# GF, the forward mask and small softplus tensors in a PSUM bank, with new instruction lists on four engines

### What does this kernel compute?

```python
# scan layer (applied in down-projected width 128; 4 heads of 64, 16 states, 7 taps)
zxbcdt = u @ in_w.T
z, xBC, dt2 = ...                                   # 256, 288 and 8 columns
dt_fw = softplus(dt2[..., :NH] + dt_bias)
dt_bw = softplus(flip(dt2[..., NH:], 1) + dt_bias)
xBC = silu(causal_conv(xBC, conv_w, conv_b))        # xs, B, C
A = -exp(A_log)
y_fw = scan(x4, dt_fw, A, B, C); y_bw = flip(scan(flip(x4), dt_bw, A, flip(B), flip(C)))
y = shifted(y_fw) + shifted(y_bw)
y = y + xs * repeat(xs @ fcD_w.T + D, 64)
yz = y * silu(z)
y = yz * rsqrt(mean(yz ** 2) + 1e-05) * norm_w
return y @ out_w.T
# then: h = x_mid + alpha * x_mid + (1 - alpha) * h;  x = x_init + h @ w_up.T + b_up
# routed layer, 8 experts of rank 16, 15 router columns
base_out = x @ base_W.T + base_b
probs = softmax(x @ router_W.T + router_b)
topk_p, topk_i = top_k(probs, 8)
h = x @ A; lora = ((h * w) @ B) * SCALING           # w: top probabilities by mapped expert
```

### Which lines change?

GF, a copy of the mask m_lt, a copy of minus A, and the rows sp_z, sp_q and sp_u of the softplus move into free columns of bank `bY`. The GpSimd clearing of GF goes; VectorE clears its first column and copies the two constants ahead of the loop. `grams` and `project_out` wait for the last readers of the bank. All four engines get a new order of steps.

```diff
@@ -104,7 +104,6 @@
         T = sb("T", [P, 2, HID])
         HB = sb("HB", [P, 2, HID])
         Mt = sb("Mt", [P, 2 * NH, CS])
-        GF = sb("GF", [P, 2, CS])
         GB = sb("GB", [P, 2, CS])
         U = sb("U", [P, 2, 2, P])
         XTC = sb("XTC", [P, 2, 2, 2, CS])
@@ -241,7 +240,6 @@
                     pool.memset(row_sel[row:row + 1, :].bitcast(F32), 1.0).then_inc(s_sel, 1)
                     pool.wait_ge(s_sel, 4 + k)
                 pool.memset(half_neg[:, :], -0.5)
-                pool.memset(GF[:, :, :], 0.0)
                 pool.memset(GB[:, :, :], 0.0)
                 pool.memset(U[:, :, :, :], 0.0)
 
@@ -524,7 +522,7 @@
         YT = NF
         XD = sb("XD", [P, 2 * NH, HD])
         GT = sb("GT", [P, P])
-        SP16 = {n: sb("sp_" + n, [P, 2, 2, NH]) for n in ("x", "a", "u", "z", "w", "p", "dt", "aa")}
+        SP16 = {n: sb("sp_" + n, [P, 2, 2, NH]) for n in ("x", "a", "w", "z", "p", "dt")}
         DD = sb("DD", [P, 2 * NH])
         SSQ = sb("SSQ", [P, 2])
         MS = sb("MS", [P, 2])
@@ -552,6 +550,13 @@
         bT = banks[4]
         bX, bY, bZ = banks[5], banks[6], banks[7]
         FC0 = 4 * CS + 16
+        GF0 = FC0 + 2 * NH
+        GF = bY[:, GF0:GF0 + 2 * CS].rearrange("p (a t) -> p a t", a=2)
+        lt_keep = bY[:, GF0 + 2 * CS:GF0 + 3 * CS]
+        DT0 = GF0 + 3 * CS
+        dt_raw = bY[:, 4 * CS:FC0].rearrange("p (a d h) -> p d a h", a=2, d=2)
+        sp_z, sp_q, sp_u = (bY[:, c:c + 4 * NH].rearrange("p (d a h) -> p d a h", d=2, a=2) for c in (4 * CS, DT0, DT0 + 4 * NH))
+        nA_keep = bY[:, DT0 + 8 * NH:DT0 + 9 * NH]
 
         NCONV, NDT, NSM = 2 * (TAPS - 1), 13, 8
         per = dict(cls_in=(1, 16), wr=1, wi=2, wsum=1, v1=1, v2=1, vsum=1,
@@ -788,23 +794,23 @@
 
                     kernel_q()
                     shift_imag()
+                    shift_none()
                     gram_back()
-                    shift_none()
                     skip()
                     root_y()
                     weights_rest()
                     root_1()
                     add_bc(1)
                     add_bc(2)
+                    add_bc(3)
                     deviation_1()
-                    add_bc(3)
                     add_bc(4)
-                    add_bc(5)
+                    carry_h()
                     root_2()
                     decays_back(0)
+                    add_bc(5)
+                    add_bc(6)
                     decays_back(1)
-                    add_bc(6)
-                    carry_h()
 
 
                 iterations(pool, body)
@@ -930,7 +936,7 @@
                     def exp_dt():
                         if H:
                             wait(act, q, dtc=2)
-                            inc(act.activation(SP16["u"][:, :, :, :], SP16["a"][:, :, :, :], ACT.Exp), "edt")
+                            inc(act.activation(sp_u, SP16["a"][:, :, :, :], ACT.Exp), "edt")
 
                     def silu_z():
                         if H:
@@ -982,22 +988,22 @@
                     norm_y(1)
                     weights_high()
                     keep_h(1, 0)
+                    keep_y()
                     keep_h(1, 1)
-                    keep_y()
                     gated_hi()
                     exp_router()
                     conv_first(2)
                     keep_bc()
                     scale_bc(1)
-                    exp_dt()
                     scale_bc(2)
                     scale_bc(3)
+                    exp_dt()
                     scale_bc(4)
-                    scale_bc(5)
                     norm_1()
                     silu_z()
                     keep_turned(0)
                     keep_w()
+                    scale_bc(5)
                     norm_2()
                     keep_turned(1)
                     scale_bc(6)
@@ -1044,32 +1050,32 @@
                         if j == 0:
                             wait(dve, q, conv0=4)
                             wait(dve, q - 1, nb=1)
-                            ins = TT(f["x"], bY[:, 256:272].rearrange("p (a d h) -> p d a h", a=2, d=2),
+                            ins = TT(f["x"], dt_raw,
                                      dtb[:, :].unsqueeze(1).unsqueeze(1).broadcast_to([P, 2, 2, NH]), ALU.add)
                         elif j == 1:
                             wait(dve, q - 1, edt=1)
                             ins = STT(f["a"], f["x"], -1.0, f["x"], ALU.mult, ALU.min)
                         elif j == 2:
                             wait(dve, q, edt=1)
-                            ins = TS(f["z"], f["u"], 2.0, None, ALU.add)
+                            ins = TS(sp_z, sp_u, 2.0, None, ALU.add)
                         elif j == 3:
-                            ins = dve.reciprocal(f["w"], f["z"])
+                            ins = dve.reciprocal(f["w"], sp_z)
                         elif j == 4:
-                            ins = TT(f["z"], f["u"], f["w"], ALU.mult)
+                            ins = TT(f["z"], sp_u, f["w"], ALU.mult)
                         elif j == 5:
-                            ins = TT(f["w"], f["z"], f["z"], ALU.mult)
+                            ins = TT(sp_u, f["z"], f["z"], ALU.mult)
                         elif j == 6:
-                            ins = TS(f["p"], f["w"], LOG1P[4], None, ALU.mult)
+                            ins = TS(f["p"], sp_u, LOG1P[4], None, ALU.mult)
                         elif j < 10:
-                            ins = STT(f["p"], f["p"], LOG1P[10 - j], f["w"], ALU.add, ALU.mult)
+                            ins = STT(sp_z if j == 9 else f["p"], f["p"], LOG1P[10 - j], sp_u, ALU.add, ALU.mult)
                         elif j == 10:
-                            ins = STT(f["p"], f["p"], LOG1P[0], f["z"], ALU.add, ALU.mult)
+                            ins = STT(sp_q, sp_z, LOG1P[0], f["z"], ALU.add, ALU.mult)
                         elif j == 11:
                             wait(dve, q - 1, nb=1)
-                            ins = STT(f["dt"], f["x"], 0.0, f["p"], ALU.max, ALU.add)
+                            ins = STT(f["dt"], f["x"], 0.0, sp_q, ALU.max, ALU.add)
                         elif j == 12:
-                            ins = TT(f["aa"], f["dt"],
-                                     negA[:, :].unsqueeze(1).unsqueeze(1).broadcast_to([P, 2, 2, NH]), ALU.mult)
+                            ins = TT(sp_u, f["dt"],
+                                     nA_keep.unsqueeze(1).unsqueeze(1).broadcast_to([P, 2, 2, NH]), ALU.mult)
                         inc(ins, "dtc")
 
                     def kernel_p():
@@ -1285,7 +1291,7 @@
                         if H:
                             wait(dve, q, asp=part + 1)
                             wait(dve, r, seg=1)
-                            inc(TT(RF[:, part, :, :], m_lt[:, :].unsqueeze(1).broadcast_to([P, 2 * NH, CS]),
+                            inc(TT(RF[:, part, :, :], lt_keep.unsqueeze(1).broadcast_to([P, 2 * NH, CS]),
                                    decays(0, part), ALU.mult), "rf")
 
                     def split_decays(part):
@@ -1294,10 +1300,10 @@
                             if part == 0:
                                 wait(dve, q, dtc=NDT)
                                 wait(dve, r, rb=2, rf=2)
-                                inc(dve.tensor_copy(AS[:, 0], SP16["aa"][:, :, :, :]), "asp")
+                                inc(dve.tensor_copy(AS[:, 0], sp_u), "asp")
                             else:
                                 wait(dve, q, asp=1)
-                                inc(TT(AS[:, 1], SP16["aa"][:, :, :, :], AS[:, 0].bitcast(F32), ALU.subtract), "asp")
+                                inc(TT(AS[:, 1], sp_u, AS[:, 0].bitcast(F32), ALU.subtract), "asp")
 
                     def final(n):
                         if E:
@@ -1317,70 +1323,70 @@
                     gram(1)
                     kernel_p()
                     gram_forth()
+                    kernel_sum()
                     gram_sum()
+                    mix_matrix()
                     shift_real()
-                    mix_matrix()
-                    kernel_sum()
                     skip_scale()
                     shift_sum()
                     add_skip()
                     times_z()
-                    gated_a()
                     mean_square()
                     conv(1, 0)
                     conv(1, 1)
                     conv(2, 0)
+                    gated_a()
                     conv(2, 1)
+                    router(0)
                     conv(3, 0)
                     conv(3, 1)
+                    conv(4, 0)
                     stats_1(0)
+                    gated_b()
+                    router(1)
+                    layer_out()
                     stats_1(1)
-                    router(0)
-                    gated_b()
-                    layer_out()
-                    router(1)
+                    gated_lo()
+                    router(2)
                     stats_1(2)
-                    gated_lo()
```

(77 more changed lines are left out.)

### What did one profiled run look like?

One profiled execution on the slowest core, in us unless ns is written; L12 is line 12 of the kernel. 1 busy time (PEld: TensorE's weight loads), 2 busy tenths in 40 slices (PEclk: granted clock), 3 DMA queues, 4 the chain that ended last, 5 costly groups with the idle time before them and its releaser, 6 DMA issues.

```text
span 2266.9 us, 51619 instructions
## 1 busy us (share of the span) xinstructions
PE 2061.0 (91%) x14131; PEld 1865.4 (82%) x14131; DVE 1785.0 (79%) x5073; ACT 1517.0 (67%) x2844; POOL 1074.4 (47%) x1291
## 2 busy tenths in 40 slices
PE   0266999999999999999999999999999999999997
PEld 0144898889888898888988889888898888988887
DVE  7555888888888888888888888888888888888764
ACT  4365777666776666766677667776667766667652
POOL 5664555444554445544454444554445544454331
PEclk9966999999999999999999999999999999999999
DMA  5101121122211222112221122211222112221211
GB/s 173 56 23 39 59 69 43 59 67 67 67 40 61 67 67 67 41 60 67 67 67 40 61 67 67 67 42 59 67 67 67 40 61 67 67 68 35 67 40 34
DMA packets 79030, 136.92 MB, mean 60 GB/s; under 512 B 10560, under 2 KB 52288, under 8 KB 78976
## 3 DMA queue, kind: packets, MB, share of 16 engines
q1 hardware_dynamic: 77536, 130.45, 18.9%
q10 hardware_dynamic: 1440, 5.83, 0.7%
HBM read 59.51 MB, written 76.74 MB: 60 GB/s over the span
## 4 chain that ended last, share of the span: by engine, by line
PE 73%; DVE 11%; issue 8%; ACT 3%; POOL 1%; DVEq 1%; ACTq 0%; POOLq 0%
PE bank L1409 27%; PE bank L1519 5%; PE bank L1509 5%; PE bank L1597 3%; PE bank L1585 3%; PE bank L1569 3%; PE bank L1474 3%; PE bank L1527 2%; DVE ST L1262 2%; PE bank L1447 2%; PE bank L1536 2%; PE bank L1538 2%; PE bank L1616 2%; PE bank L1485 1%; PE bank L1449 1%
## 5 line engine op out<-in xcount | busy, mean ns | idle before, releaser
L1409 PE MATMUL bank<-w_hi,XHI 128*128 128x384 f32 (+1 forms) x1560 | 612.2, 392 | 0.0
L1409 PE MATMUL bank<-w_hi,XLO 128*128 128x384 f32 (+1 forms) x1560 | 530.9, 340 | 0.0
L1409 PE MATMUL bank<-w_lo,XHI 128*128 128x384 f32 (+1 forms) x1560 | 529.9, 340 | 0.0
L1034 DVE SCALAR_TENSOR_TENSOR CX<-bank,cw,CX 128x252 f32<-128x252 f32 (+5 forms) x804 | 326.6, 462 | 66.1 <-ACT CX L830 66.1
L787 POOL TENSOR_TENSOR CB<-CB,CM 48x252 f32<-48x252 f32 (+5 forms) x402 | 292.8, 728 | 111.0 <-ACT CM L815 81.4
L815 ACT ACTIVATE T<-bank 64x512 f32<-64x512 f32 x256 | 152.2, 594 | 275.7 <-PE bank L1509 271.0
L1409 PEld LDWEIGHTS bank<-w_hi,XHI 128*128 128x128 f32 x1560 | 298.2, 191 | 36.3 <-issue 25.1
L1409 PEld LDWEIGHTS bank<-w_lo,XHI 128*128 128x128 f32 x1560 | 295.2, 189 | 10.8
L1409 PEld LDWEIGHTS bank<-w_hi,XLO 128*128 128x128 f32 x1560 | 293.5, 188 | 0.0
L1509 PE MATMUL bank<-VB,W 128*128 128x256 f32 x512 | 142.1, 401 | 91.5 <-DVE W L1099 89.7
L744 POOL TENSOR_TENSOR RS<-VE,half_neg 128x1 f32<-128x1 f32 x65 | 35.6, 547 | 375.4 <-DVE VE L1226 375.4
(11 more groups left out here) (260 smaller groups left out, 5245.7 us busy)
## 6 DMA issues: line engine op xcount, KB each, us to landing
carried<-T SPq DMA_DIRECT2D x65, 512.0 KB, 4.6
T<-carried SPq DMA_DIRECT2D x65, 512.0 KB, 3.9
out<-HB SPq DMA_DIRECT2D x129, 256.0 KB, 3.1
XTC<-in_x SPq DMA_DIRECT2D x64, 128.0 KB, 3.5
w_raw<-in_w_all ACTq DMA_DIRECT2D x8, 584.0 KB, 11.3
tables<-tab SPq DMA_DIRECT2D x8, 560.0 KB, 3.8
TB<-tables SPq DMA_DIRECT2D x64, 70.0 KB, 2.9
carried<-U SPq DMA_DIRECT2D x65, 64.0 KB, 3.5
```

The source lines that it names most:

```text
L1034: inc(STT(CX[:, c, :, s:CS], src[:, :, 0:CS - s], cw[:, c, k:k + 1], CX[:, c, :, s:CS], ALU.mult, ALU.add), "conv")
L1409: ins = mm(bank[:, 0:c1 - c0], xs_[:, 1 - p, k, :], ws[:, k, c0:c1], start=(start and k == 0 and n == 0), stop=(last == k and n == 2))
```

### What were the times without the change?

| | before |
|---|---|
| median of 3 runs | 2268.3 us |
| profiled execution, its time / span | 2268.66 / 2266.9 us |
| TensorE matmul busy, whole span | 2061.0 us (91%) |
| TensorE matmul busy, 800 to 1200 us | 391.57 us of 400 (98%) |
| VectorE busy, whole span / 800 to 1200 us | 1785.0 us (79%) / 328.81 us |
| ScalarE busy, whole span | 1517.0 us (67%) |
| GpSimd busy, whole span | 1074.4 us (47%) |
| forward mask product RF (L1288) | x134, mean 964 ns |
| backward mask product RB (L771, GpSimd) | x134, mean 1236 ns |
| granted TensorE clock, 800 to 1200 us | 1.00 |

### What did the forecast say?

TensorE, 98% busy in steady passes, was taken to set the pace. Standing still 1.0 us less, minus 0.2 us for a new wait, gave 0.8 us a pass, 52 us over 65 passes: 2216 us, range 2180 to 2256.

### What happened to the run time?

New time over old: 0.972, so faster.

The changed kernel takes 2205.1 us (median of 4 runs, 2202.9 to 2208.3) against 2269.5 us before: ratio 0.972, 95% interval 0.970 to 0.973. That is 64 us, or 0.99 us on each of 65 passes. A pass went from 31.5 to 30.5 us.

A forecast was written before the change was run, and what follows sets the result against it.

The forecast's parts named there:

- That TensorE sets the pace and a pass shortens only by its standing still: Steady passes: TensorE is 98% busy, so a pass shortens only where its stream stands still.
- That the new VectorE order takes 1.0 us of standing still out of the stretch before the turn: Output projection to turn: about 1.5 us less VectorE work, 0.54 us of TensorE work put behind; 1.0 us a pass left.
- That the PSUM operands save nothing themselves: Ahead of the mix and last split: shorter VectorE products only keep those from becoming waits, saving nothing themselves.
- The durations: VectorE products with a PSUM operand: GF times dt 0.7 to 1.0 us shorter, each forward mask product some 0.25 us.
- The 0.2 us charged for a new wait at the first state product: TensorE's first state product: a new wait, charged at 0.2 us a pass against the gain.
- The strongest way to the other side: Broadcast product stays 1533 ns, mix waits 0.35 us, later splits as much; with GpSimd's carry early, kernel ends at 2280 us.

### Why the prediction came out right, and where it did not

**The main cause.** TensorE, the engine that sets the pace, stands still 1.0 us less on each pass of 31.5 us, and 65 passes make the 64 us. Neither half of the change does it: with the PSUM operands alone the kernel took 2249.4 us and with the lists alone 2263.4 us, against 2269.5 before and 2205.1 with both. The new order shortens what VectorE does between the output projection and the turn of the routed weights (TensorE's transpose of them), and brings GpSimd's carry, a step of 1.2 us, forward; and only with the softplus rows in PSUM does no small product on the way to the turn stand still under that carry. With those rows alone put back in SBUF, a 16-column product took 1.02 us in 7 of 13 passes for 0.17, the turn waited 0.8 us a pass again (10.4 us over 13), and the kernel took 2239.0 us. With the carry put back late as well the product took 0.17 us in every pass and the turn waited 4.4 us, but the mix waited longer and the kernel took 2248.7 us. Not measured are the whole change with the carry late, the new lists of ScalarE and GpSimd by themselves, and GF and the mask apart.

**That TensorE sets the pace and a pass shortens only by its standing still** was right: the same 14131 matmuls at the same granted clock, waits of 2.05 us a pass before and 1.04 after.

**That the new VectorE order takes 1.0 us of standing still out of the stretch before the turn** was nearly right in size: the stretch from the output projection's last weight load to the turn's shortened from 9.80 to 8.46 us on average with one 0.54 us product less in it, so by 0.80 us, and the waits inside it fell by 0.91. The reading behind it was not: the prediction took the stretch as filled by VectorE's list rather than by matmuls, but 5.3 of its 10 us on the chain are TensorE's own work. Nor does the order do it alone: with all operands back in SBUF it gained 6 us, as the turn itself waited 10.4 us in 400 us again. With VectorE's old order against the other new lists the kernel took 2302.3 us, and with TensorE's old order 2269.3 us, so it is also no gain of one list.

**That the PSUM operands save nothing themselves**, and are needed only so that the mix and the last split don't wait, is the step that failed. They saved 20 us under the old lists, where the turn waited 5.6 us in 400 us for 9.1, and they are worth 58 us under the new ones (2263.4 less 2205.1): 34 for the softplus rows, the other 24 for GF and mask. The prediction looked for the disturbance in the wide products only. It did not ask which small steps on the path to the turn stood under a GpSimd step (under the old lists they were 0.56 us a pass longer in SBUF than in PSUM), nor which would come to lie under the carry.

**The durations** were right: GF times dt lost 0.85 us (0.7 to 1.0 forecast) and a mask product 0.28 (0.25 forecast). The excess over 693 ns was GpSimd's disturbance, as taken.

**The 0.2 us charged for a new wait at the first state product** was not there: the mix ends at 1213.57 in the trace after and the state product starts at 1213.57. With the lists alone it was there, at 2.3 us in 400 us or 0.18 a pass, so here too the PSUM operands saved something. Without this term the sum is 1.0 us a pass where 0.99 was measured; that the two meet so closely is in part luck, as the stretch before the turn gave 0.8 to 0.9 us of it.

**The strongest way to the other side** (the wide product stays slow, the carry comes early, 2280 us) was tried by putting all operands back in SBUF: the mix waited 5.5 us in 400 us for 3.2, 0.2 us a pass where 0.35 was forecast, and the carry did harm, but by the softplus product. The second root did come some 0.3 us late behind the carry in 6 of 13 passes there, and as much in the changed kernel (its input is ready at 1199.40 and it starts at 1199.75, as the carry ends), where no wait of TensorE followed from it. The kernel with all operands in SBUF ended at 2263.4 us.

### What carries over to other kernels?

Before moving a long GpSimd instruction, list the VectorE steps that will lie under it, down to the smallest: here steps with both inputs in SBUF waited for its end with as few as 16 columns, and with one input in PSUM they did not. When lists of several engines and operand places change together, measure the halves apart: here 20 us and 6 us gave 64 together, and the lists of two engines mixed with old ones were as slow as before or slower. Count standing time in the wait rows of the pacing engine's weight loads; the two busy shares here, 98% and 100%, say little of where the 3% came from.

### What did the runs show of the hardware?

A VectorE product of 128x16 with both inputs in SBUF took 1.02 us when it started 0.19 to 0.20 us behind a GpSimd step of 1.2 us, and ended within 0.03 us of that step. It took 0.17 us when it started only 0.10 to 0.12 us behind, and when the GpSimd step had been moved away. With one input in PSUM, in the kernel after, it took 0.17 us in all 13 passes, 0.08 to 0.18 us behind the same step. The disturbance also moves when it is not removed: with GF in PSUM and the new order, the next step with two SBUF inputs under the same GpSimd product rose from 685 to 932 ns, and the squaring in the softplus, whose input stayed in SBUF, took 431 ns in the kernel after where it had taken 176.

Two SBUF inputs are not the only case. In the kernel before, the softplus step u + 2 has one input, in SBUF, and its output there. It took 0.61 us in 6 of 13 passes, ending 0.03 us behind a GpSimd step (1232.88 and 1232.85), and 0.17 in the others. With both in PSUM it took 0.17 in all. The blocked steps end earlier than their own duration after GpSimd's end, each by about 0.14 us: the wide products, 0.68 us long, end 0.54 us after it, and the product of 0.17 us 0.02 us after it.

It also goes the other way. GpSimd's 128x128 copy took 750 ns before, when it started under VectorE's slow product, and 286 ns in the same place with the PSUM operands under the old lists, and its mask products went from 1237 to 1044 ns, with nothing changed in their own operands. The page "SBUF — State Buffer" of the Trainium skill says in the section "SBUF: two separate sides" that whichever starts first keeps the shared ports for its whole instruction and the other fully blocks. The product that ends with the carry agrees, at 1.02 us for 0.17. The passes in which it started some 0.1 us behind the carry's recorded start and took 0.17 us do not, as the trace records them.
